# Cross-attention stage of an attention and mixture-of-experts kernel: unrolled steps of four sequences, 32-row score products, 512-wide exps, probabilities scaled after the values product

## The edit

All of `block_a` is rewritten as Python-unrolled steps; `block_b` changes only in how it reads the three big tiles. The pipeline is three groups deep (ten steps, the last two without scores). x and ctx come through rings of four and three groups. Each sequence of a group has a strip of 32 partitions in `q_r` and `k_r`; a PSUM bank holds one sequence with four heads; a mask product 512 wide starts each bank. The negated row maxima are transposed, copied out and added to the scores by a matmul with a selector, so one exp takes a whole bank without a bias. Row sums are halvings on GpSimd and a reduction on VectorE; their reciprocals are transposed, spread by four matmuls and multiplied onto the values product. The transposes of the expert weights are spread over the first two steps. `src_all`, `q_all` and `k_all` are laid out [feature, sequence, token]. Of `block_a` only the new side is shown, without its waits.

```diff
-            k_all = sb("k_all", [P, T, S], ctx=heads)
+            k_all = sb("k_all", [P, S, T], ctx=heads)
 # q_all and src_all alike
...
+            def front_q(g, weights, bank):        # once with wq, once with wq_sw
+                for h in range(NH):
+                    for b in range(GB):
+                        mm = nc.tensor.matmul(bank[b * HD:(b + 1) * HD, h * T:(h + 1) * T], weights[:, h, :],
+                                              xn_t[:, b * T:(b + 1) * T], start=True, stop=True)
+            def front_k(g):
+                for n, weights in enumerate((wk, wk_sw)):
+                    for b in range(GB):
+                        mm = nc.tensor.matmul(f0[b * HD:(b + 1) * HD, n * T:(n + 1) * T], weights[:, :],
+                                              mn_t[:, b * T:(b + 1) * T], start=True, stop=True)
+            def scores(g):
+                for b in range(GB):
+                    rows = slice(b * S, (b + 1) * S)
+                    one = b * S + g * GB + b
+                    nc.tensor.matmul(ps_s[:, b, :], ident_bf[rows, one:one + 1].to_broadcast([S, T]),
+                                     mask_bf[rows, :].unsqueeze(1).to_broadcast([S, NH, T]), start=True, stop=False,
+                                     skip_group_check=True)
+                for h in range(NH):
+                    for b in range(GB):
+                        rows = slice(b * HD, (b + 1) * HD)
+                        mm = nc.tensor.matmul(ps_s[:, b, h * T:(h + 1) * T], q_r[rows, g % 2, h, :], k_r[rows, g % 2, :],
+                                              start=False, stop=False, skip_group_check=True)
+                        if h == NH - 1:
+                            mm.then_inc(sc_ps, 1)
+            def maximum(g):
+                for b in range(GB):
+                    nc.vector.tensor_reduce(neg_max[:, b * NH:(b + 1) * NH],
+                                            ps_s[:, b, :].rearrange("p (h s) -> p h s", h=NH), AX_X, ALU.max, negate=True)
+            def turn_neg(g):
+                nc.tensor.transpose(f1[0:16, 0:P], neg_max[:, :], ident[:, :]).then_inc(neg_ps, 1)
+            def evac_neg(g):
+                nc.scalar.activation(neg_t[:, :], f1[0:16, 0:P], ACT.Copy).then_inc(neg_sb, 1)
+            def fold(g):
+                for b in range(GB):
+                    nc.tensor.matmul(ps_s[:, b, :], neg_t[:, :], sel_a[:, b, :, :], start=False, stop=True)
+            def exps(g, b):
+                nc.scalar.activation(ex[:, b, :], ps_s[:, b, :], ACT.Exp).then_inc(exp_sb, 1)
+            def sums(g, k):
+                rows = tree[:, 2 * k * NH:2 * (k + 1) * NH, :]
+                probs = ex[:, 2 * k:2 * k + 2, :].rearrange("p b (h s) -> p (b h) s", h=NH)
+                nc.gpsimd.tensor_tensor(rows[:, :, :], probs[:, :, 0:64], probs[:, :, 64:128], ALU.add)
+                nc.gpsimd.tensor_tensor(rows[:, :, 0:32], rows[:, :, 0:32], rows[:, :, 32:64], ALU.add)
+                nc.gpsimd.tensor_tensor(rows[:, :, 0:16], rows[:, :, 0:16], rows[:, :, 16:32], ALU.add)
+            def reciprocals(g):
+                nc.vector.tensor_reduce(row_sum[:, :], tree[:, :, 0:16], AX_X, ALU.add).then_inc(recs_sb, 1)
+                nc.vector.reciprocal(row_rec[:, :], row_sum[:, :]).then_inc(recs_sb, 1)
+            def turn_rec(g):
+                nc.tensor.transpose(f0[0:16, 0:P], row_rec[:, :], ident[:, :]).then_inc(rect_ps, 1)
+            def broadcast_rec(g):
+                for b in range(GB):
+                    mm = nc.tensor.matmul(r0[:, b * T:(b + 1) * T], spread[:, b, :, :], rec_t[:, :], start=True, stop=True)
+            def scale_enc(g):
+                nc.vector.tensor_tensor(enc_t[:, :], r0[:, :], enc_u[:, :], ALU.mult).then_inc(enct_sb, 1)
...
+            def norm_ctx(g):                      # on GpSimd; normed(g), the second layer norm, on ScalarE
+                nc.gpsimd.tensor_tensor(mn[:, :, :], c_t[:, g % CR, :, :],
+                                        rstd_in[:, g % 2, GB:].unsqueeze(2).to_broadcast([P, GB, D]), ALU.mult)
+            def evac_bk(g):                       # evac_src and evac_bq alike
+                nc.scalar.activation(k_all[:, g * GB:(g + 1) * GB, :], r0[:, :], ACT.Identity,
+                                     bias=vec[:, V_INB + 1:V_INB + 2]).then_inc(rear_sb, 1)
...
 # order of TensorE in a step, as calls:
+ scores(g); turn_rec(g-1); turn_src(g-2); attend(g-1); turn_x(g+1); turn_c(g+1); back_q(g-2); turn_neg(g)
+ front_q(g+1, wq, f0); back_k(g-2); fold(g); front_q(g+1, wq_sw, f1); broadcast_rec(g-1); turn_probs(g, 0)
+ out_proj(g-1); turn_probs(g, 1); front_k(g+1); front_v(g+1); turn_probs(g, 2); turn_probs(g, 3)
...
 # block_b
-                    nc.scalar.activation(k_bd[:, c % 2, :, h, :], k_all[:, c * CT:(c + 1) * CT, :], ACT.Copy,
+                    nc.scalar.activation(k_bd[:, c % 2, :, h, :], k_all[:, :, c * CT:(c + 1) * CT].rearrange("p s t -> p t s"), ACT.Copy,
                                          scale=quad_mask[:, h:h + 1]).then_inc(kbd_sb, 1)
...
-                                                  q_all[rows, c * CT + t, :], k_bd[rows, c % 2, t, :, :],
+                                                  q_all[rows, :, c * CT + t], k_bd[rows, c % 2, t, :, :],
...
-                                              src_all[:, c * CT + q * 4 + i, :], wv_m[:, h, :], start=True, stop=True)
+                                              src_all[:, :, c * CT + q * 4 + i], wv_m[:, h, :], start=True, stop=True)
```

More of the change, by code:

```diff
@@ L180, in block_a @@
[L180 to L190, removed]
+        shift1 = sb("shift1", [P, GB])
+        ld_x = [sem(f"ld_x{i}") for i in range(XR)]
+        ld_c = [sem(f"ld_c{i}") for i in range(CR)]
+        ld_k, ld_id, ld_vec, ld_w, ld_rope, ld_p = (
+            sem(n) for n in ("ld_k", "ld_id", "ld_vec", "ld_w", "ld_rope", "ld_p"))
@@ new lines, in block_a @@
+        sc_ps, max_sb, neg_ps, neg_sb, fold_ps, exp_sb, recs_sb, rect_ps, rect_sb = (
+            sem("a_" + n) for n in ("sc", "max", "neg_ps", "neg_sb", "fold", "exp", "rec", "rect_ps", "rect_sb"))
+        pt_ps, pt_sb, enc_ps, encu_sb, bc_ps, enct_sb, op_ps, x1_sb = (
+            sem("a_" + n) for n in ("pt_ps", "pt_sb", "enc_ps", "encu", "bc_ps", "enct", "op_ps", "x1"))
+        st1, var1_s, rstd1_s, shift1_s, src_sb = (
+            sem("a_" + n) for n in ("st1", "var1", "rstd1", "shift1", "src"))
@@ new lines, in evac_src, with evac_bq @@
+            def evac_src(g):
+                act.wait_ge(rear_ps, 3 * g + 1)
+                nc.scalar.activation(src_all[:, g * GB:(g + 1) * GB, :], r0[:, :], ACT.Copy).then_inc(rear_sb, 1)
+            def evac_bq(g):
+                act.wait_ge(rear_ps, 3 * g + 2)
+                if g == 0:
+                    act.wait_ge(small, 7)
+                nc.scalar.activation(q_all[:, g * GB:(g + 1) * GB, :], r0[:, :], ACT.Identity,
+                                     bias=q_bias[:, 0:1], scale=FD ** -0.5).then_inc(rear_sb, 1)
@@ L388, in _ @@
-            run_steps(act, NG, step)
-            evac_enc(NG - 1)
-            evac_src(NG - 1)
-            keep_src(NG - 1)
-            evac_bq(NG - 1, (NG - 1) % 2)
-            evac_bk(NG - 1)
+            nc.scalar.activation(proj_t[:, :, :], r1[:, :], ACT.Copy).then_inc(vec_sb, 1)
+            evac_v(0)
+            for g in range(NG + 2):
+                head, front, mid, rear = g < NG, g + 1 < NG, 1 <= g <= NG, 2 <= g
+                if g == 0:
+                    weights_hi(0, r0)
+                    weights_hi(1, r1)
+                if mid:
+                    evac_rec(g - 1)
+                if rear:
+                    evac_src(g - 2)
+                if g == 1:
+                    weights_hi(8, r0)
+                if mid:
+                    evac_enc(g - 1)
+                if front:
+                    evac_x(g + 1)
+                    evac_c(g + 1)
+                if rear:
+                    evac_bq(g - 2)
+                if g == 0:
+                    weights_hi(2, r0)
+                    weights_hi(3, r1)
+                if g == 1:
+                    weights_hi(9, r0)
+                if head:
+                    evac_neg(g)
+                if rear:
+                    evac_bk(g - 2)
+                if g == 0:
+                    weights_hi(4, r0)
+                    weights_hi(5, r1)
+                if g == 1:
+                    weights_hi(10, r0)
+                if head:
+                    exps(g, 0)
+                    exps(g, 1)
+                    evac_probs(g, 0)
+                    exps(g, 2)
+                    evac_probs(g, 1)
+                    exps(g, 3)
+                    if g == 0:
+                        weights_hi(6, r0)
+                        weights_hi(7, r1)
+                    if g == 1:
+                        weights_hi(11, r0)
+                    if front:
+                        evac_v(g + 1)
+                    evac_probs(g, 2)
+                    evac_probs(g, 3)
```

(194 more changed lines are left out.)

764 lines of the change are left out of this document (327 added, 437 removed).

## The program it belongs to

```python
def xattn(x, mem_seq, mem_mask, rms_scale, q_w, kv_w, out_w):   # 4 heads, 1 KV head, HEAD_DIM 32, WIDTH 128
    xn, mn = rmsnorm(x, rms_scale), rmsnorm(mem_seq, rms_scale)
    q = einsum('BTD,NDH->BTNH', xn, q_w)
    k, v = einsum('BSD,cKDH->cBSKH', mn, kv_w)
    q = apply_rope(q, arange(S, T + S)) * HEAD_DIM ** -0.5
    k = apply_rope(k, arange(S))
    logits = einsum('BTKGH,BSKH->BKGTS', q, k)
    probs = softmax(where(mem_mask, logits, -2.3819763e+38))
    enc = einsum('BKGTS,BSKH->BTKGH', probs, v)
    return einsum('BTNH,NHD->BTD', enc, out_w)

def ffn(src, ...):             # E=8 experts, top 2, F=512, 16 heads of 8 attending over axis 0
    qkv = src @ in_proj_w.T + in_proj_b
    x = ln(src + attention(qkv) @ out_w.T + out_b)
    return ln(x + moe_top2(x))

# x, ctx: (32, 128, 128); mask: (32, 128), one row a sequence
x = x + xattn(layernorm(x), ctx, mask, ...)
return x + ffn(layernorm(x), ...)
```

## Baseline

| what | value |
|---|---|
| median of 3 runs | 661.07 us (652.08 to 662.78) |
| the profiled execution's own time | 651.86 us |
| its span, granted TensorE clock | 650.1 us, 0.833 of full |
| PE busy | 494.9 us (76%) |
| PEld busy | 391.1 us (60%) |
| DVE busy | 296.0 us (46%) |
| ACT busy | 300.2 us (46%) |
| POOL busy | 245.8 us (38%) |
| chain that ended last, by engine | PE 44%, issue 6%, POOL 5%, ACT 4% |

### One profiled run, no edit

One profiled execution on the slowest core, in us unless ns is written; L12 is line 12 of the kernel. 1 busy time (PEld: TensorE's weight loads), 2 busy tenths in 40 slices (PEclk: granted clock), 3 DMA queues, 4 the chain that ended last, 5 costly groups with the idle time before them and its releaser, 6 DMA issues.

```text
span 650.1 us, 15395 instructions
## 1 busy us (share of the span) xinstructions
PE 494.9 (76%) x5805; PEld 391.1 (60%) x5805; DVE 296.0 (46%) x1073; ACT 300.2 (46%) x712; POOL 245.8 (38%) x239
## 2 busy tenths in 40 slices
PE   0999899999998389888888874059999999992000
PEld 0667666667666166666667663049999999991000
DVE  2656875776544232445635445402122221242992
ACT  0655675765566244565555440024535445350332
POOL 1113432343231000034445445604655656554453
PEclk9976997978687556999988985559999999997555
DMA  9984422441344510012221121543677686642342
GB/s 279 322 266 168 183 105 78 182 182 47 135 183 177 188 35 2 3 54 60 61 69 52 45 60 50 189 134 112 190 218 243 181 252 198 198 142 88 124 116 62
DMA packets 67907, 88.27 MB, mean 136 GB/s; under 512 B 8989, under 2 KB 40424, under 8 KB 67844
## 3 DMA queue, kind: packets, MB, share of 16 engines
q1 hardware_dynamic: 58612, 73.46, 35.0%
q0 software_dynamic: 4992, 8.54, 3.9%
q10 hardware_dynamic: 4240, 5.41, 2.4%
HBM read 44.69 MB, written 42.94 MB: 135 GB/s over the span
## 4 chain that ended last, share of the span: by engine, by line
PE 44%; issue 6%; POOL 5%; ACT 4%; DVE 2%; DMA 2%; SPq 0%; POOLq 0%; ACTq 0%
PE bank L1637 13%; PE bank L1473 5%; PE bank_s L1456 3%; PE bank_s L1495 3%; POOL sorted_rows L1397 2%; PE bank L1513 2%; PE bank_s L1626 2%; PE bank_s L1628 2%; PE bank L1628 2%; PE bank L1626 2%; PE bank_s L1614 2%; PE bank_s L1627 2%; PE bank L1627 2%; PE bank L1520 1%; POOL src_all L1432 1%
## 5 line engine op out<-in xcount | busy, mean ns | idle before, releaser
L1416 POOL DMA_INDIRECT expert_rows<-ex,k_bd x92 | 91.2, 991 | 83.8 <-DVE ex L1308 61.9
L1637 PE MATMUL bank<-k_bd,k_all 128*128 128x128 f32 x736 | 85.9, 275 | 0.0
L1637 PEld LDWEIGHTS bank<-k_bd,k_all 128*128 128x128 f32 x736 | 84.1, 192 | 0.1
L1397 POOL DMA_INDIRECT sorted_rows<-x_row,dest x64 | 62.4, 976 | 27.1 <-issue 17.3
L1074 ACT ACTIVATE k_all<-bank_s,k_bd 128x512 f32<-128x512 f32 x46 | 31.7, 689 | 80.9 <-PE bank_s L1628 80.9
L337 ACT ACTIVATE probs_both<-bank_s,neg_max 128x128 f32<-128x128 f32 x128 | 45.2, 375 | 29.6 <-DVE neg_max L469 29.6
L1301 DVE TENSOR_TENSOR x_lo<-bank_s,x_hi 128x512 fp32r<-128x512 f32 x23 | 15.9, 692 | 89.0 <-ACT x_hi L1066 89.0
L695 PE MATMUL bank_s<-k_r,q_r 32*128 32x128 f32 x256 | 53.5, 336 | 0.0
L588 POOL TENSOR_TENSOR probs_both<-probs_both,row_rec 128x512 f32<-128x512 f32 x16 | 16.7, 1041 | 94.5 <-DVE row_rec L476 94.5
L1473 PE MATMUL bank<-wv_m,src_all 128*32 128x128 f32 x1024 | 40.3, 303 | 11.8 <-ACT v_bd L995 7.3
L695 PEld LDWEIGHTS bank_s<-k_r,q_r 32*128 32x128 f32 x256 | 44.4, 219 | 2.5
(11 more groups left out here) (210 smaller groups left out, 1129.9 us busy)
## 6 DMA issues: line engine op xcount, KB each, us to landing
sorted_rows<-fill SPq DMA_DIRECT2D x8, 2376.0 KB, 8.9
wr<-wtab_r SPq DMA_DIRECT2D x23, 512.0 KB, 4.6
k_bd<-wtab_f SPq DMA_DIRECT2D x23, 322.0 KB, 5.2
k_bd<-sorted_rows SPq DMA_DIRECT2D x23, 264.0 KB, 2.9
wtab_r<-x_row SPq DMA_DIRECT2D x2, 2048.0 KB
residuals<-x SPq DMA_DIRECT2D x8, 512.0 KB, 2.9
q_all<-expert_rows SPq DMA_DIRECT2D x8, 512.0 KB, 3.9
x_all<-in_x SPq DMA_DIRECT2D x8, 256.0 KB, 5.8
```

The costliest lines, as they stand in the source:

```text
L1397: nc.gpsimd.indirect_dma_start(xs[:, :], bass.IndirectOffsetOnAxis(dest[:, c, k, q:q + 1], 0), x_row[:, k, c * NQ + q, :], None).then_inc( ...
L1416: nc.gpsimd.indirect_dma_start(y_all[:, :], bass.IndirectOffsetOnAxis(xt[:, j % XB, q, D:D + 1].bitcast(U32), 0), y_sb[:, j % 2, q, :], No ...
L1637: mm = nc.tensor.matmul(bank[:, q * D:(q + 1) * D], hid[:, j % 2, f, q * P:(q + 1) * P], wf[:, j % WB, f * P:(f + 1) * P], start=(f == 0 a ...
```

## Timing with the edit

Slower: a run takes 5.2% more time than it did.

The changed kernel takes 688.19 us (median of 4 runs, 686.06 to 692.36) against 657.33 us for the kernel before: ratio 1.0518, 95% interval 1.0421 to 1.0615. It is slower by 5%. Some executions of a kernel run some per cent longer at a lower granted TensorE clock, whatever the kernel, so each ratio and interval compares only the runs near the fastest of either kernel and can differ from the ratio of the medians.

What follows compares the result with a forecast made beforehand. The prediction took the matmul engine to bound the kernel where the change acts, busy 20.37 of 22 us a step. 661 - 21 + 12 gave 652, set at 649 us because the profiled execution ran below the median; range 624 to 676.

Steps and rivals of the forecast that it cites:

- 21 us gained in the first stage: First stage: 2.3 us a step, 18 us over eight steps, plus perhaps 3 us from an earlier first step.
- the price of the layout: Second stage: strided copies into k_bd and strided weight loads pay back 12 us of the gain.
- The term for ScalarE's copies: Second stage: strided reads add about 0.4 us to each of 32 copies into k_bd, 13 us, perhaps 5 on the path.
- a quarter on the loads of `src_all`: Second stage: strided weight loads of src_all, holding 30.1 us, take a quarter longer, about 7 us.
- dense stores are worth nothing: First stage: three strided stores of 1097 ns each become dense, but lie off the bound.
- The sum by TensorE's work: First stage: TensorE's work a step falls net from 8.9 to 6.6 us, 2.3 us a step.
- the earlier start: First stage: an earlier first step is worth perhaps 3 us.
- as cheaply as hoped: First stage: score products on four row strips at 47 ns a record, 1.5 us a step against about 6.5.
- The rival named: Second stage: src_all's loads double (+30 us), copies cost 5, new steps gain only 10: 686 us; chance of slower 0.18.

## Looking back

### Why the prediction failed

The prediction said 649 us with a range of 624 to 676: 21 us gained in the first stage, 12 us paid back in the second for the layout. Measured were 688.2 us, 31 above the kernel before.

**The main cause.** The change stores the three tiles that pass from the first stage to the second by sequence, and the second reads them by token, each float32 element 512 bytes from the one before. The old kernel with that layout and nothing else took 694.3 us against 658.4; the new first stage with the old layout took 650.9 us. In the trace the strided reads add 44.3 us to the second stage (209.1 to 253.4 us), and the new first stage gives back only 8.8. The step of the prediction that failed is the price of the layout: +12 us, where the stage grew by 44.3.

**The term for ScalarE's copies was mis-sized, and its path was misread.** The prediction gave +0.4 us to each of the 32 copies into `k_bd` and put 5 of 13 us on the path. They grew from 711 to 1384 ns on average. They stand in ScalarE's order ahead of the copy of the row maxima, for which the matmuls wait that fold the maxima into the scores, and the exps behind those. With only these copies strided, and all that TensorE loads dense, the second stage was 28 us longer (237.1 for 209.1). Busy ScalarE time grew by 15 us, so the stage lost more than the copies grew. Moved behind the exps of their unit, with the stride kept, they cost 15.7 us in place of 28, so the place made about 12 of it.

**The clock was left out.** With strided copies and dense weight loads, TensorE did the same work as with all dense, and was busy for 145.9 us in place of 126.1 from the first to the last score product. Its mean granted clock there was 0.80 against 0.93: it spent more of the stretch at 1.2 GHz rather than 2.4 GHz. Of the 28.9 us by which that stretch grew, 19.8 is matmul time and 9.1 is idle time. The added matmul time is the clock's: ScalarE's strided reads don't slow TensorE itself, as its loads of `src_all` kept their shortest, median and longest time (106, 110 and 178 ns in that kernel and in the kernel before the change). In one unit looked at, TensorE stood idle for 0.64 us for the maxima in place of 0.29, the granted clock then fell from 1.00 to 0.50, and the eight transposes took 1.91 us in place of 1.04. The Trainium skill, "TensorE: Matmul & The Clock Gate", Part 1, says that the array runs at half its clock by default and that activity releases it; the traces agree as far as they go: the same stage was granted 0.93 with short copies and 0.80 with long ones. How the clock falls with the length and number of the waits isn't shown by these runs; the share of idle time alone doesn't rank them.

**Strided weight loads cost more than themselves.** The prediction allowed a quarter on the loads of `src_all`, 7 us, and put no price on those of `q_all`. The former went from 121 to 209 ns each (at full clock from 109 to 224, about double), the latter from 117 to 194. With only TensorE's loads strided the second stage was 32.4 us longer (241.5 us), and the reason isn't in TensorE's rows alone: ScalarE's copies into `k_bd`, dense in that kernel, took 1160 ns in place of 711, and VectorE's dense normalisation 540 in place of 345. At a granted clock of 0.95 to 1.00, eleven copies that ran beside a group of 32 such loads took 1587 to 1723 ns, and eleven that ran beside none took 704 to 759; in the kernel with all three tiles by token, where most copies run beside dense loads, none took longer than 722. So the loads lengthen the same wait for the maxima, 1.01 us in the unit looked at in place of 0.29. That is a likely reason why the two parts don't add up (28 + 32 against 44): either one alone makes the same copies long. The Trainium skill, "SBUF — State Buffer", section "Door 1: The DMA port swizzle", states that an access which crosses to a new 16-byte line pays a penalty, and that float32 can be strided for free up to 4 elements. The trace agrees on the penalty: a stride of 128 elements took ScalarE's copy from 711 to 1189 ns and, at a granted clock of 1.00, a weight load of 32 columns from 109 to 224. The same page, section "Who interferes with whom", holds that only the port pair shared by VectorE and GpSimd causes contention and that PE and ACT never wait on anyone. Here page and measurement differ: with no other change than the layout of the tiles that TensorE loads, ScalarE's copies took 1160 ns for 711. The measurement decides; by what path TensorE's loads hold ScalarE up stays open.

**That dense stores are worth nothing is neither shown nor refuted.** The prediction gave the stores nothing, as TensorE bounded the stage. With the layout alone changed, the old first stage ended at 214.4 us in place of 227.1. But 4.9 of these 12.7 us were there before the first store ran, and the three steps from there took 64.8 us in both kernels, at the same granted clock of 0.89, though each store had become shorter (1.10 to 0.69 us for Q). The other 7.8 us came in the second half, at 0.82 against 0.73. TensorE does wait for the store of Q there (about 0.9 us in one step of the kernel before), which stands between the two projections that share one bank, so some of it may be the stores'; a clock that ran differently for another reason would look the same. The new first stage took 218.3 us with dense stores and 221.6 with all three strided (one more copy a step on ScalarE in it), but 216.2 and 216.4 with some of them strided, so its 3.3 us are hardly more than the spread.

**The first stage gained 8.8 us in place of 21.** The sum by TensorE's work was right for the scores, but TensorE was no longer the bound. The prediction expected 18 us over eight steps and 3 from the earlier start. The first exp came 5.8 us earlier (41.0 to 35.2) and the stretch from first to last exp fell by 11.6 us (161.9 to 150.3), but the drain behind the last exp grew by 8.6 (24.2 to 32.8), as the pipeline is a group deeper. Score products ran as cheaply as hoped, 36 ns a record; TensorE fell from 20.37 us busy in 22 to 16.04 in 20, and a chain through the other engines seems to have taken over. The timeline of a step of the changed kernel:

```profile
146.73 1.09 ACT L317 ACTIVATE pt_a<-bank_s 128x512 f32<-128x512 f32 x2 [0.19 <-PE bank_s L742]
...
147.98 0.46 POOL L626 TENSOR_TENSOR tree<-tree 128x128 f32<-128x128 f32 x1
...
148.40 1.02 POOL L633 TENSOR_TENSOR rstd<-var,neg_half 128x4 f32<-128x4 f32 x1
...
150.72 0.16 DVE L521 SCALAR_TENSOR_TENSOR shift<-mv,rstd 128x4 f32<-128x4 f32 x1
...
150.92 1.65 ACT L328 ACTIVATE x<-x,shift,rstd 128x128 f32<-128x128 f32 x4 [3.11 <-DVE shift L521]
...
152.62 1.10 PE L787 MATMUL bank<-ident,x 128*128 128x128 f32 x4 [0.74 <-ACT x L328]
153.65 1.93 PE L756 MATMUL bank<-pt_a,v_tok 128*32 128x128 f32 x32
...
157.69 0.27 PE L731 MATMUL bank<-ident,neg_max 128*16 128x128 f32 x1
```

The power for the layer norm waits on GpSimd behind the halvings of the row sums, the shift on VectorE behind the next group's statistics; ScalarE idles 3.11 us for it, and the transposes of the maxima stand in TensorE's order behind what waits for ScalarE. I argued this chain from the trace and took nothing of it away in a run.

**The rival named came near by its sum more than by its parts.** It doubled the loads of `src_all` for +30 us, gave the copies 5 and the new steps 10, and came to 686 us; 688.2 was measured. The loads did double at full clock, and the first stage gave 8.8. But the copies alone cost 28 us in place of 5, a good part of the loads' 32 came through ScalarE and the clock, and the two overlap. The stage grew by 44 us in place of 35, and the sum began at 661 us where the median is now 657. That it came within 3 us is in part luck.

### What to carry to other kernels

Where a tile passes between two stages in two orders, one side pays for the stride. Count the instructions on either side and see what runs beside them: here eight groups of three stores stood against 2048 records of weight loads and 32 copies. An engine that is 50% busy can still set the pace if its long instruction stands ahead of a short one that TensorE waits for, and then a lower clock can add to the loss (here 28 us for 15 us of longer copies). A wait that is moved often comes back elsewhere: behind the exps the same copies held up the next scores.

### What the runs showed of the hardware

- TensorE's strided weight loads (32 columns of float32, 512 bytes apart) slow dense instructions of ScalarE and VectorE that run beside them: a dense 128x512 copy ran up to 1723 ns in place of 722, a 128x128 normalisation up to 1371 in place of 506, in the kernel where nothing else was strided in that stage. Dense loads beside the same copy did nothing to it (704 to 722 ns). In the other direction ScalarE's strided copies left TensorE's dense loads as they were (106 to 178 ns, median 110, with and without).
- Such a strided load took 224 ns in place of 109 at a granted clock of 1.00.
- ScalarE's own strided read of 128x512 float32 took 1132 to 1262 ns when TensorE's loads were dense, against 704 to 722 for a dense one; a strided write of that size 1084 to 1143, against 687 for the dense one.
- Products on four different strips of 32 rows, into four banks, took 36 ns of busy time a record, and those on one strip and into one bank at a time, with mask products between, 203.
